# Threshold comparisons moved from VectorE to ScalarE in quarters, with small work on GpSimd and the lora products early

## The diff under test

- The comparison with a threshold leaves VectorE. ScalarE computes Relu(nrm - threshold) into msk, whose bits are nonzero where the weight lies above, in quarters of 128 x 512, two after each of the first six Toeplitz copies. VectorE overlays the code in the same quarters, with merges between them.
- lora_B and lora_A load on ScalarE's queue at the start. TensorE puts the four lora products between the last x transposes, and ScalarE copies all four out before it copies out any impulse response.
- GpSimd fills quant with the lowest code and computes the two length masks; its gather of the condition matrices waits for the last part of x, and its mean products wait until the effective weight is complete.
- VectorE normalises the first two quarters before the thresholds arrive. `own` is computed after the effective weight, and the sums of mean_part start after five merges, two after each merge until they have caught up.

```diff
--- before.py
+++ after.py
@@ -229,9 +228,6 @@
             sp.dma_start(cb[:, :], bass.AP(codebook.tensor, 0, [[0, P], [1, NCODE]])).then_inc(S["in_cb"], 16)
             for g in range(NG):
                 sp.dma_start(xrows[:, g, :], x_rows[g]).then_inc(in_x[g], 16)
-                if g == 9:
-                    sp.dma_start(lb[:, :, :], lora_B.rearrange("(t p) r -> p t r", p=P)).then_inc(S["in_lb"], 16)
-                    sp.dma_start(la[:, :], lora_A).then_inc(S["in_la"], 16)
             sp.dma_start(w_in[:, :, :], weight.rearrange("(t p) i -> p t i", p=P)).then_inc(S["in_w"], 16)
             for k, lengths in enumerate((len_conv, len_gate)):
                 sp.dma_start(leni[:, k, :], bass.AP(lengths.tensor, 0, [[0, P], [1, B]])).then_inc(S["in_len"], 16)
@@ -299,9 +295,24 @@
             g.tensor_scalar(d_one[:, :], dcol[:, :], 1.0, None, ALU.add).then_inc(S["d_one_ready"], 1)
+            pool.wait_ge(S["init"], 1)
+            g.tensor_copy(quant[:, :, :].rearrange("p t (g k) -> p (t g) k", k=P), scodes[:, 0, :].unsqueeze(2).to_broadcast([P, 16, P])
+                          ).then_inc(S["init"], 1)
+
+
+            pool.wait_ge(in_x[NG - 1], 16)
             pool.wait_ge(S["in_cond"], 16)
             g.indirect_dma_start(wsel[:, :], None, cond_W.rearrange("k c d -> k (c d)"),
                                  bass.IndirectOffsetOnAxis(ap=condi[:, 0:1].bitcast(U32), axis=0)).then_inc(S["sel_in"], 16)
+
+
+            pool.wait_ge(S["in_len"], 32)
+            g.tensor_copy(lenf[:, :, :], leni[:, :, :]).then_inc(S["len_sb"], 1)
+            pool.wait_ge(S["len_sb"], 1)
+            for c in range(NC):
+                g.tensor_scalar(keep[:, c, :], lenf[:, 0, :], pcol[:, 0:1], float(P * c), ALU.subtract, ALU.is_gt)
+                last = g.tensor_scalar(mask2[:, c, :], lenf[:, 1, :], pcol[:, 0:1], float(P * c), ALU.subtract, ALU.is_gt)
+            last.then_inc(S["masks"], 1)
             pool.wait_ge(S["raw_ready"], 4)
@@ -314,6 +325,8 @@
             g.tensor_scalar(wsel[:, ::H + 1], wsel[:, ::H + 1], 1.0, None, ALU.add).then_inc(S["sel_eye"], 1)
+            pool.wait_ge(S["weff"], 4)
+            pool.wait_ge(S["masks"], 1)
             for i in range(NPAIR):
                 pool.wait_ge(S["conv_used"], i + 1 if i < NPAIR - 1 else ALL_USED)
                 if i >= 4:
@@ -332,6 +345,8 @@
             act.dma_start(condi[:, :], cond.rearrange("(b o) -> b o", o=1)).then_inc(S["in_cond"], 16)
             act.dma_start(dcol[:, :], D.rearrange("(o h) -> o h", o=1)).then_inc(S["in_d"], 16)
             act.dma_start(cin[0:H, :, :], C).then_inc(S["in_c"], 16)
+            act.dma_start(lb[:, :, :], lora_B.rearrange("(t p) r -> p t r", p=P)).then_inc(S["in_lb"], 16)
+            act.dma_start(la[:, :], lora_A).then_inc(S["in_la"], 16)
             act.wait_ge(S["consts"], 1)
             a.activation(warm[:, :], quarter_rad[:, :], ACT.Tanh).then_inc(S["warm"], 1)
@@ -389,6 +404,8 @@
             a.activation(sU[:, 1, :, :], fU[:, 1, :, :], ACT.Sin, scale=-TWO_PI).then_inc(S["sin_done"], 1)
             square(5)
             x_evac(5)
+            act.wait_ge(S["lbT_done"], 1)
+            a.mul(lbT[:, :], psX[0][0:R, :], 0.5).then_inc(S["lbT_sb"], 1)
             square(6)
             x_evac(6)
             square(7)
@@ -397,17 +414,19 @@
             for h0, h1 in FACTOR_PARTS:
                 a.activation(sV[:, h0:h1, :], fV[:, h0:h1, :], ACT.Sin, bias=phase_rad[:, 0:1], scale=-TWO_PI).then_inc(S["sin_done"], 1)
             x_evac(8)
-            act.wait_ge(S["lbT_done"], 1)
-            a.mul(lbT[:, :], psX[0][0:R, :], 0.5).then_inc(S["lbT_sb"], 1)
-            for g in range(9, 14):
-                x_evac(g)
-            kernels_out(0)
+            delta_evac(0)
+            x_evac(9)
+            delta_evac(1)
+            x_evac(10)
+            x_evac(11)
+            delta_evac(2)
+            x_evac(12)
+            delta_evac(3)
+            x_evac(13)
             x_evac(14)
             x_evac(15)
-            delta_evac(0)
-            delta_evac(1)
-            kernels_out(1)
-            kernels_out(2)
+            for k in range(len(K_PARTS)):
+                kernels_out(k)
             def upper(i):
@@ -424,10 +443,19 @@
             def matrices_upper(b):
+                act.wait_ge(S["own_ready"], 1)
                 act.wait_ge(S["weff"], 4)
                 act.wait_ge(S["sel_loaded"], 16 * GB)
                 a.activation(g_hi[:, :, :].rearrange("p g (b d) -> p g b d", b=GB)[:, :, b, :], wrows[:, :, :], ACT.Copy,
                              scale=own[:, b:b + 1]).then_inc(S["g_hi_ready"], 1)
+
+            def beyond(j, t):
+
+                act.wait_ge(S["below_ready"], 1)
+                act.wait_ge(S["nrm_sb"], t + 1)
+                if j:
+                    act.wait_ge(S["overlaid"], 4 * (j - 1) + t + 1)
+                a.activation(msk[:, t, :].bitcast(F32), nrm[:, t, :], ACT.Relu, bias=below[:, j:j + 1]).then_inc(S["beyond"], 1)
             def mt_upper(c):
                 act.wait_ge(S["wT_done"], c + 1)
@@ -444,10 +472,12 @@
                     a.copy(toep[:, 0, 0, :], hank[:, 0, 0, ::-1]).then_inc(S["turned_first"], 1)
                     act.wait_ge(in_hank[0], 16)
                     a.copy(toep[:, 0, 1, :], hank[:, 0, 1, ::-1]).then_inc(S["turned"], 1)
-                    delta_evac(2)
-                    delta_evac(3)
                 else:
                     a.copy(toep[:, i % NSLOT, :, :], hank[:, i % NSLOT, :, ::-1]).then_inc(S["turned"], 1)
+
+                if i < 2 * FAST_SLOTS:
+                    beyond(i // 2, 2 * (i % 2))
+                    beyond(i // 2, 2 * (i % 2) + 1)
                 if i >= UPPER_LAG:
                     upper(i - UPPER_LAG)
                 if i >= LOWER_WEFF:
@@ -559,6 +589,7 @@
             bb = bim[0:H, :]
             dve.wait_ge(S["par_chain"], n["par_chain"])
             v.tensor_scalar(xx, aa, dt, -1.0, ALU.mult, ALU.mult).then_inc(S["tanh_in"], 1)
+            v.tensor_scalar(scodes[:, 0, :], scale, cb[:, 0:1], None, ALU.mult).then_inc(S["init"], 1)
             dve.wait_ge(S["in_imag"], 16)
             par_step(v.tensor_scalar, w, bb, dt, None, ALU.mult)
             clip_high(1)
@@ -699,14 +730,22 @@
             dve.wait_ge(S["in_w"], 16)
             v.reciprocal(inv_scale[:, :], scale).then_inc(S["scale_ready"], 1)
-            for t in range(4):
+            def raw(t):
                 dve.wait_ge(S["delta_sb"], t + 1)
                 v.tensor_tensor(w_in[:, t, :], w_in[:, t, :], dlt[:, t, :], ALU.add).then_inc(S["raw_ready"], 1)
-            dve.wait_ge(S["scale_ready"], 1)
-            for t in range(4):
+
+            def normalise(t):
                 dve.wait_ge(S["raw_ready"], t + 1)
                 v.tensor_tensor(nrm[:, t, :].rearrange("p (g k) -> p g k", k=P), w_in[:, t, :].rearrange("p (g k) -> p g k", k=P),
                                 inv_scale[:, 4 * t:4 * t + 4].unsqueeze(2).to_broadcast([P, 4, P]), ALU.mult).then_inc(S["nrm_sb"], 1)
+
+            raw(0)
+            raw(1)
+            dve.wait_ge(S["scale_ready"], 1)
+            normalise(0)
+            normalise(1)
+            raw(2)
+            raw(3)
             m = [0]
@@ -717,29 +756,18 @@
-            v.tensor_reduce(own[:, :], ident[:, :].rearrange("p (h b) -> p b h", b=GB), AX_X, ALU.add).then_inc(S["own_ready"], 1)
-
-            dve.wait_ge(S["in_len"], 32)
-            par_step(v.tensor_copy, lenf[:, :, :], leni[:, :, :])
-            dve.wait_ge(S["par_chain"], n["par_chain"])
-            for c in range(NC):
-                v.tensor_scalar(keep[:, c, :], lenf[:, 0, :], pcol[:, 0:1], float(P * c), ALU.subtract, ALU.is_gt)
-                last = v.tensor_scalar(mask2[:, c, :], lenf[:, 1, :], pcol[:, 0:1], float(P * c), ALU.subtract, ALU.is_gt)
-            last.then_inc(S["masks"], 1)
-
-
-            v.tensor_scalar(scodes[:, 0, :], scale, cb[:, 0:1], None, ALU.mult).then_inc(S["init"], 1)
-            dve.wait_ge(S["init"], 1)
             q4 = quant[:, :, :].rearrange("p t (g k) -> p (t g) k", k=P)
-            v.tensor_copy(q4, scodes[:, 0, :].unsqueeze(2).to_broadcast([P, 16, P])).then_inc(S["init"], 1)
             dve.wait_ge(S["slot_done"], 1)
             v.tensor_copy(slots[:, :, :], psA[:, 0:128].rearrange("p (k j) -> p k j", k=2)).then_inc(S["slots_sb"], 1)
             dve.wait_ge(S["slots_sb"], 1)
             link(v.tensor_tensor(slots[:, 0, :], slots[:, 0, :], over[:, :], ALU.add))
+            v.tensor_scalar(below[:, :], slots[:, 0, 0:FAST_SLOTS], -1.0, None, ALU.mult).then_inc(S["below_ready"], 1)
             v.tensor_tensor(scodes[:, 1:, :], slots[:, 1, 0:FAST_SLOTS].unsqueeze(2).to_broadcast([P, FAST_SLOTS, 16]),
                             scale.unsqueeze(1).to_broadcast([P, FAST_SLOTS, 16]), ALU.mult).then_inc(S["codes_ready"], 1)
             dve.wait_ge(S["codes_ready"], 1)
+            normalise(2)
+            normalise(3)
```

(73 more changed lines are left out.)

## The computation

```python
# x: (64, 32, 512)
x = x + mask1 * (causal_conv(x, K_h) + D_h * x)      # K_h: impulse response of each channel h, length 512
y = masked_mean(x, over t)                            # (64, 32)
x = x + x * sigmoid(conv5(y))[:, :, None]
# quantised weight, 512 x 512, groups of 128 along the inputs
lora_delta = lora_B @ lora_A * 0.5
cb = codebook / clip(max(abs(codebook)), 1e-8)        # 64 codes, in no order
normalized = (weight + lora_delta) / scale
idx = searchsorted((cb[:-1] + cb[1:]) * 0.5, normalized)
w_eff = cb[idx] * scale + lora_delta
x = x + x @ w_eff.T
x = x + einsum("bct,bcd->bdt", x, W[condition])
```

## Baseline

| | before |
|---|---|
| median of three runs | 145.28 us |
| the profiled execution's own time | 145.96 us |
| its span | 142.8 us |
| TensorE matmul busy | 123.2 us (86%) |
| VectorE busy | 110.7 us (78%) |
| ScalarE busy | 62.5 us (44%) |
| GpSimd busy | 28.9 us (20%) |
| convolution on TensorE, first to last product | 31.1 to 80.1 us |
| VectorE busy from 40 to 65 us | 24.7 of 25 us |
| TensorE busy from 40 to 65 us | 20.3 of 25 us |
| granted TensorE clock, 30 to 35 and 45 to 50 us | 0.66 and 0.67 |
| three overlays of codes (copy_predicated, 128 x 2048) | 9.2 us in all |
| one merge (copy_predicated, 128 x 512) | 0.73 us |

### One profiled run, no edit

How to read it: one execution, slowest core, us unless ns; L and a number is a source line. 1 busy time by engine, 2 the same in 40 slices (tenths; PEclk the granted TensorE clock), 3 DMA queues, 4 the chain that set the end, 5 groups by cost and what they waited for, 6 DMA issues and landing times.

```text
span 142.8 us, 2080 instructions
## 1 busy us (share of the span) xinstructions
PE 123.2 (86%) x705; PEld 105.0 (74%) x705; DVE 110.7 (78%) x250; ACT 62.5 (44%) x112; POOL 28.9 (20%) x39
## 2 busy tenths in 40 slices
PE   0396498969993999689999799999999999999991
PEld 0374485649982998689999688888888887888890
DVE  5899999919999999999757999869555555573351
ACT  0387995647503543639996700071111111111131
POOL 7400000005403644619833600000000000000000
PEclk9999959986997799999999999999999999999999
DMA  1899993198990597282700000000112111133313
GB/s 16 264 271 324 310 388 93 45 325 291 271 330 12 148 212 234 69 248 94 246 3 0 0 0 5 0 0 0 73 73 78 73 73 73 73 147 147 147 73 149
DMA packets 14379, 19.22 MB, mean 135 GB/s; under 512 B 5410, under 2 KB 5474, under 8 KB 14370
## 3 DMA queue, kind: packets, MB, share of 16 engines
q1 hardware_dynamic: 13024, 18.75, 40.2%
q0 software_dynamic: 80, 0.26, 0.8%
q10 hardware_dynamic: 1266, 0.09, 0.6%
HBM read 14.56 MB, written 4.54 MB: 134 GB/s over the span
## 4 chain that ended last, share of the span: by engine, by line
PE 53%; DVE 32%; DMA 7%; issue 3%; ACT 1%; SPq 1%; DVEq 0%
PE psC L1001 10%; PE psC L1004 10%; PE psC L1009 10%; PE psC L989 9%; DVE quant L775 6%; DVE msk L772 3%; DMA hank<-kpad 3%; DVE xT L750 3%; DVE pm L490 2%; DMA cb<-in_condB_codebook_dram 2%; DVE quant L802 2%; DVE nrm L708 2%; DMA kpad<-ksb 2%; PE psX L1025 1%; PE psX L1023 1%
## 5 line engine op out<-in xcount | busy, mean ns | idle before, releaser
L989 PE MATMUL psC<-xT,toep 128*128 128x256 f32 (+1 forms) x248 | 41.9, 330 | 5.9 <-DVE xT L750 4.7
L989 PEld LDWEIGHTS psC<-xT,toep 128*128 128x128 f32 x248 | 39.1, 203 | 8.7 <-DVE xT L750 5.3
L870 DVE SCALAR_TENSOR_TENSOR y_lo<-psC,gate,y_hi 128x512 fp32r<-128x512 f32 (+1 forms) x16 | 11.5, 716 | 18.3 <-ACT y_hi L471 18.3
L471 ACT ACTIVATE y_hi<-psC,gate 128x512 fp32r<-128x512 f32 (+1 forms) x16 | 10.3, 662 | 31.9 <-PE psC L1009 12.1
L1001 PE MATMUL psC<-mt_hi,x_hi 128*128 128x512 f32 (+1 forms) x64 | 21.8, 383 | 0.7 <-ACT x_hi L422 0.7
L1004 PE MATMUL psC<-mt_lo,x_hi 128*128 128x512 f32 (+1 forms) x64 | 21.9, 382 | 0.0
L908 PE MATMUL psC<-ident,xrows 128*128 128x128 f32 x64 | 12.1, 354 | 7.2 <-DMA xrows<-in_x_dram 7.2
L415 ACT CAST x_hi<-xT 128x512 fp32r<-128x512 f32 x15 | 9.2, 618 | 17.1 <-DVE xT L750 17.1
L450 ACT COPY toep<-hank 128x1024 f32<-128x1024 f32 x15 | 15.6, 1042 | 2.1 <-DMA hank<-kpad 1.2
L1009 PE MATMUL psC<-mt_hi,x_lo 128*128 128x512 f32 (+1 forms) x64 | 16.2, 380 | 0.0
L908 PEld LDWEIGHTS psC<-ident,xrows 128*128 128x128 f32 x64 | 9.7, 182 | 8.5 <-issue 5.9
(11 more groups left out here) (217 smaller groups left out, 169.5 us busy)
## 6 DMA issues: line engine op xcount, KB each, us to landing
hank<-kpad SPq DMA_DIRECT2D x15, 512.0 KB, 4.3
xrows<-in_x_dram SPq DMA_DIRECT2D x16, 256.0 KB, 7.1
out_dram<-osb SPq DMA_DIRECT2D x8, 256.0 KB, 2.1
out_dram<-quant SPq DMA_DIRECT2D x8, 256.0 KB, 2.0
w_in<-in_L_cond_weight_dram SPq DMA_DIRECT2D x1, 1024.0 KB, 9.3
hank<-kpad SPq DMA_DIRECT2D x2, 256.0 KB, 4.0
wsel_dram<-wsel SPq DMA_DIRECT2D x1, 256.0 KB, 5.5
wrows<-wsel_dram SPq DMA_DIRECT2D x4, 64.0 KB, 4.0
```

Of the source, the lines that this page charges most:

```text
L471: a.activation(y_hi[:, g % 4, part], y_bank(g, step)[:, part], ACT.Copy, scale=gate[:, g:g + 1]).then_inc(S["y_hi_sb"], 1)
L870: v.scalar_tensor_tensor(y_lo[:, g % 4, part], y_bank(g, step)[:, part], gate[:, g:g + 1], y_hi[:, g % 4, part].bitcast(F32), ALU.mult, AL ...
L989: last = m.matmul(conv_bank(i, j)[:, o:o + n], toep[:, i % NSLOT, j, d * P:(d + 1) * P], xh[:, 0:n // GB, :], start=(d == 0), stop=(d == N ...
```

## A guess before measuring

VectorE was taken to set the pace where the change acts; first pair at 33 us plus 11.6 + 28.8 + 1.8 us ends the convolution at 75.2 instead of 80.1 us, about 4.9 us less: 140.4 us, range 138.2 to 144.0.

## Measured

The kernel now needs 1.9% more time.

The changed kernel took 148.28 us (median of four, 147.62 to 149.33) against 145.51 us for the kernel before in the same session: a ratio of 1.019, 95% interval 1.011 to 1.028. It is slower by about 2.8 us, where 140.4 us had been forecast. The profiled execution took 147.62 us; its span is 145.1 us.

The account below looks back on a forecast made before the run.

Parts of the forecast that it names:

- The step that failed: Ahead of the convolution: six ScalarE copies, 3 us against 1.24 us idle, send the first impulse responses some 1.8 us later.
- The step that held: Convolution stretch: comparisons and small work leave VectorE, TensorE stops waiting for merges; pairs and transposes take 11.6 + 28.8 + 1.8 us.
- The sum: End of the convolution: 33 + 11.6 + 28.8 + 1.8 = 75.2 us against 80.1, about 4.9 us less.
- the forecast 33 us: Start of the convolution: late responses, their write and the Hankel load put the first pair near 33 us instead of 31.1.
- The way to the other side: Convolution stretch: ScalarE's queue and mean products tie merges, overlays and copies into one loop; 146.5 us, chance 0.07.

## Review

### Why the prediction was wrong

The prediction was 140.4 us; measured were 148.28 us. Point by point:

- **The main cause of the slowdown.** The four lora products and the remaining x transposes now stand between TensorE's last wait and the first impulse response, and TensorE goes through most of them at 1.2 GHz instead of 2.4 GHz. The granted clock was 0.50 from 21.6 to 31.9 us; one product took 2.07 us instead of 1.09. The first impulse response came at 31.95 us instead of 22.90, and through the write to DRAM and the Hankel load the convolution started at 39.13 us instead of 31.11. With products and copies put back behind the impulse responses, and all else of the change kept, the kernel took 141.0 us, 3.5 us less than the kernel before in its session; the changed kernel took 148.3 us, 2.8 us more in its own. That makes 6.3 us.
- **How much of it is the clock.** With 14 transposes, whose results nobody reads, put into TensorE's idle time ahead of the products, one and the same program took 141.65 or 147.6 us, at a mean clock of 0.985 or 0.938: 6.0 us. By the traces 4.7 us of it lie ahead of the convolution and 1.3 us in its first pairs. The products' own work, at full clock, costs little: the convolution then starts at 34.4 us, against 33.5 us with the products put back.
- **What brought the clock down.** In the changed kernel TensorE stood still for 1.61 us until 19.13 us, waiting for ScalarE's scaled lora_B, and the clock fell at 21.6 us, within work without a gap. All four executions had the low mean clock; with 1.16 us of idle time there two of four had it, and with none (26 unread transposes) none of six. But in the kernel before with the early products alone, 1.76 us of idle time brought it in eight executions of eleven, so the length of the idle time doesn't settle it. Nor does idle time alone do it: with the products put back TensorE idled 1.51 us at the same place, and the clock stayed at 1.00 until 33.6 us; its work had gaps afterwards. So the runs suggest the pair, idle time and then a dense stretch, without proving it. Why the clock then stayed down for the whole of that dense stretch remains unexplained. In the kernel before it fell too, after 1.97 us of idle time and within gapless work, but came back after 3.4 us (17.6 to 21.0 us). The Trainium skill (TensorE: Matmul & The Clock Gate, "What's actually happening") has two states, 1.2 GHz for idle and 2.4 GHz for busy; the levels agree with the trace, 0.50 and 1.00. By that table sustained busy work should have brought 2.4 GHz back; the trace has ten busy microseconds at 0.50, and the measurement decides.
- **The step that failed.** The prediction did see that the copies ahead of the first impulse response delay it, but it took them from ScalarE alone: six copies of 0.5 us less 1.24 us of idle time, 1.8 us. It priced nothing for TensorE, whose queue held the same four products plus seven blocks of transposes, and nothing for a lower clock there; ScalarE in fact stood idle for 4.6 us waiting for TensorE. Measured: the convolution started 8.0 us late. By the starts in the traces of the variants, one execution each, these are 4.7 us for the clock, 0.9 us for the products at full clock (with the unread transposes in front of them), 1.4 us for GpSimd's fill and 0.9 us for the rest of the change (39.13, 34.39, 33.48, 32.04 and 31.11 us). That one term, 6.2 us too small, is most of the miss of 7.9 us; the convolution's own stretch, 1.2 us longer than forecast, is the next part.
- **A cost that was not seen.** GpSimd's fill of quant at 8.24 us held VectorE for its whole length, 1.88 us on a step of 0.14 us, in the middle of the parameter chain. With the products already put back, moving the fill to VectorE as well brought the median from 141.0 down to 139.74 us, 1.3 us, or 0.8 us without the slowest execution; that is small against the 2.1 us over which the first of the two spreads. In the changed kernel as it stands the same edit didn't bring the convolution forward (39.36 us), because the clock fell 3 us earlier. The Trainium skill (SBUF — State Buffer, "Who interferes with whom") says that a VectorE instruction with two SBUF inputs, against a GpSimd one that reads SBUF, waits until the other is done; the trace agrees, 1.88 and 1.89 us.
- **The step that held.** The forecast had the convolution, once started, take 42.2 us instead of 49, with comparisons on ScalarE and small work off VectorE. The sum took a pair of channels at full clock at 2.4 us, though the text before it says 2.5; in the changed kernel's chain of waits it is 2.35 us, so the 2.4 was the right size. The stretch took 43.4 us in the changed kernel, 41.9 us with the products put back and 43.1 us with products and fill put back. The 43.4 contain a low clock of 6.8 us at the convolution's start (38.7 to 45.5 us), where the other two show 3.4 us. The kernel with both put back took 139.74 us, ratio 0.966 (0.962 to 0.970): this part of the change is worth 4.8 us, close to the 4.9 us that the sum said for the whole. The closeness is in part luck, since its convolution started 1.0 us before the forecast 33 us and took 0.9 us longer.
- **The way to the other side.** The prediction gave a slower kernel a chance of 0.07, and the way that it named was a loop in which ScalarE, merges and overlays wait for one another. The kernel did get slower, but not by that way: in the changed kernel TensorE had no wait inside the convolution's first eleven pairs.

### What to carry to other kernels

When work moves earlier, sum it on every engine whose queue it enters, not only on the one that copies its result: here TensorE's queue in front of the head of the critical chain was the one that mattered. Price TensorE's work there at both of its clocks, above all where a short wait stands before a stretch without gaps. And keep GpSimd's large elementwise operations away from chains of small VectorE steps. Where such a fill goes instead matters too: put on VectorE just ahead of the thresholds it brought the start of the convolution 1.4 us forward, but its end only 0.3 us; ScalarE's first comparison then waited 1.83 us for them instead of 0.68.

### What the runs showed of the hardware

The granted clock stayed at 0.50 for ten microseconds and more of gapless TensorE work (21.6 to 31.9 us in the changed kernel, 18.6 to 32.2 us with the fill back on VectorE), where the kernel before shows 3.4 us (17.6 to 21.0 us). At the start of the convolution it was at 0.50 for 6.8 us in the changed kernel and for 3.4 us in the kernel before (31.3 to 34.7 us). And one program can have two times: 141.65 or 147.6 us with the 14 unread transposes, 144.1 to 144.9 or 146.5 to 148.7 us with the early products alone in the kernel before, at higher and lower mean clocks. Why it stayed low so long wasn't settled.
